# Gated cross-attention with a tree-routed feed-forward: work of one batch row placed among the score units of another, and spare products ahead of the slots

## What was changed

Five things are moved or added. (1) Transposes of x and the context and the q and k projections of row b+2 go from behind the units of row b to fixed places among them (after units 2, 6, 11, 18); only the v projection stays behind. (2) The second normalisation, transposes and node scores of row b-1 go among the units of row b; VectorE takes one of the normalisation's steps per unit. Row 3's stay behind. (3) The max units of the next row begin at unit 8 and are spread over the rest. (4) The small constants are loaded from ScalarE's queue, no longer from GpSimd's, and the first normalisation stands ahead of the waits for them. (5) Ahead of the slots TensorE waits for 12 of the first tree's 16 scatters and then issues 24 bf16 products of 512 columns (a matrix of ones by the one-hot leaf selection) into a bank that nobody reads then.

```diff
+EARLY, WARM = 12, 24
+MAX_FROM = 8
+LN_STEPS = 21
+LN_AT, X2T_AT, NODE_AT = 1, 30, 35
+XT_AT, CT_AT, Q_AT, K_AT = 2, 6, 11, 18
...
-        uses += front(0) + front(1) + [("a", ("m", 0))]
+        uses += front(0, ["xt", "ct", "q", "k", "v"]) + front(1, ["xt", "ct", "q", "k", "v"]) + [("a", ("m", 0))]
         for b in range(B):
-            uses += [("d", ("t", b, hg)) for hg in range(NG - 1)]
+            if b + 2 < B:
+                uses += front(b + 2, ["xt", "ct", "q"])
+            uses += [("d", ("t", b, 0))]
+            if b + 2 < B:
+                uses += front(b + 2, ["k"])
+            uses += [("d", ("t", b, 1))]
+            if b:
+                uses += scores(b - 1)
+            uses += [("d", ("t", b, NG - 2))]
             if b + 1 < B:
                 uses += [("a", ("m", b + 1))]
             uses += [("d", ("t", b, NG - 1))]
             if b + 2 < B:
-                uses += front(b + 2)
+                uses += front(b + 2, ["v"])
             uses += back(b)
+        uses += scores(B - 1)
...
+        def maxima_due(n):
+
+            return max(0, min(NU * NG, (n + 1 - MAX_FROM) * NU * NG // (NU * NG - MAX_FROM)))
...
             load_ctx(1)
-            bounce(0)
-            bounce(1)
+            bounce_out(0)
+            bounce_in(0)
+            bounce_out(1)
+            load_ctx(2)
+            bounce_in(1)
             load_minus_max(0)
...
-                    load_ctx(b + 2)
+                    bounce_out(b + 2)
+                if b + 3 < B:
+                    load_ctx(b + 3)
                 if b + 1 < B:
                     load_minus_max(b + 1)
                 if b + 2 < B:
-                    bounce(b + 2)
+                    bounce_in(b + 2)
...
+                    if i == 0:
+                        sp.wait_ge(xs_early, 16 * EARLY)
+                    sp.wait_ge(xs_out[i // PAIRS], 16 * (T - EARLY if i < PAIRS else T))
...
-            def small(dst, src):
...
+                            xs_early if s == 0 and t < EARLY else xs_out[s], 16)
...
-            act.wait_ge(small_in, 16 * SMALLS)
-            nc.scalar.activation(tg[:, :], gates[:, :], ACT.Tanh).then_inc(tanh_done, 1)
+            with nc.allow_non_contiguous_dma(reason="three vectors of 256 elements"):
+                act.dma_start(bias[:, 0, :], bq.rearrange("(a p) -> p a", p=P)).then_inc(bias_in, 16)
+                act.dma_start(bias[:, 1, :], bk.rearrange("(a p) -> p a", p=P)).then_inc(bias_in, 16)
+            def small(dst, src):
+                act.dma_start(dst, src).then_inc(small_in, 16)
+
+            small(gates[:, 0:1], g_x.to_broadcast([P, 1]))
+            small(gates[:, 1:2], g_f.to_broadcast([P, 1]))
...
+                        if b and NU * hg + u == X2T_AT + 2:
+                            evac(("x2t", b - 1, 0), XT[:, 0, :], ps_a[:, :])
+                        if b + 2 < B:
+                            if NU * hg + u == XT_AT + 2:
+                                evac_xt(b + 2)
+                            if NU * hg + u == CT_AT + 2:
+                                evac_ct(b + 2)
+                            if NU * hg + u == Q_AT + 2:
+                                evac_q(b + 2)
+                            if NU * hg + u == K_AT + 2:
+                                evac_k(b + 2)
...
+            def second_norm_pe(b):
...
-            front_pe(0)
-            front_pe(1)
+            for b in range(2):
+                turn_x(b)
+                turn_ctx(b)
+                project_q(b)
+                project_k(b)
+                project_v(b)
...
                     if n < NU * NG:
                         exp_unit(b, n)
-                        if b + 1 < B:
-                            max_unit(b + 1, n)
+                    if b + 1 < B:
+                        for m in range(maxima_due(n - 1), maxima_due(n)):
+                            max_unit(b + 1, m)
                     for hg, j in due.get(n, []):
                         pv(b, hg, j)
                     if n > NU and n % NU == PV_LAG + 2:
                         by_token(b, n // NU - 1)
+                    if b + 2 < B:
+                        if n == XT_AT:
+                            turn_x(b + 2)
+                        if n == CT_AT:
+                            turn_ctx(b + 2)
+                        if n == Q_AT:
+                            project_q(b + 2)
+                        if n == K_AT:
+                            project_k(b + 2)
+                    if b and n == X2T_AT:
+                        second_norm_pe(b - 1)
+                    if b and n == NODE_AT:
+                        node_scores_pe(b - 1)
                 if b + 1 < B:
                     minus_max(b + 1)
                 by_token(b, NG - 1)
                 if b + 2 < B:
-                    front_pe(b + 2)
+                    project_v(b + 2)
                 back_pe(b)
-
+            second_norm_pe(B - 1)
+            node_scores_pe(B - 1)
...
+            pe.wait_ge(xs_early, 16 * EARLY)
+            for _ in range(WARM):
+                nc.tensor.matmul(ps_pv[:, :], onesb[:, :], sel[:, 0:512], start=True, stop=True)
             pe.wait_ge(w1_in, 48)
             pe.wait_ge(leaf_ready, 1)
...
+            def second_norm(b, step):
+
+                if step < LN_STEPS:
+                    row_stats(TB * b, TB * (b + 1), step)
+                elif step < LN_STEPS + TB:
+                    ins = normed(TB * b + step - LN_STEPS)
+                    if step == LN_STEPS + TB - 1:
+                        ins.then_inc(xn_ready, 1)
...
-            dve.wait_ge(small_in, 16 * SMALLS)
+            dve.wait_ge(x_in[0], 16)
+            for step in range(LN_STEPS):
+                row_stats(0, TB, step)
+            norm_in(0)
+            dve.wait_ge(bias_in, 32)
             nc.vector.tensor_scalar(bias[:, 0, :], bias[:, 0, :], QSCALE[0], None, ALU.mult).then_inc(bias_done, 1)
             dve.wait_ge(bias_done, 1)
-            dve.wait_ge(x_in[0], 16)
-            row_stats(range(TB))
-            norm_in(0)
+            dve.wait_ge(small_in, 16 * SMALLS)
             evac(("w", 1), copy(WKT[:, :, :], wide))
             evac(("w", 3), copy(WOT[:, :, :], wide))
...
-                    if k < NU * NG and b + 1 < B:
-                        take_max(b + 1, k)
+                    if b + 1 < B:
+                        for m in range(maxima_due(k - 1), maxima_due(k)):
+                            take_max(b + 1, m)
                     if k > NU and k % NU == PV_LAG + 3:
                         normalise(b, k // NU - 1)
+                    if b + 2 < B:
+                        if k == XT_AT + 2:
+                            evac_xt(b + 2)
+                        if k == CT_AT + 2:
+                            evac_ct(b + 2)
+                        if k == Q_AT + 2:
+                            evac_q(b + 2)
+                        if k == K_AT + 2:
+                            evac_k(b + 2)
+                    if b:
+                        if LN_AT <= k:
+                            second_norm(b - 1, k - LN_AT)
+                        if k == X2T_AT + 2:
+                            evac(("x2t", b - 1, 1), copy(XT[:, 1, :], ps_d[:, :]))
+                        if k == NODE_AT + 2:
+                            evac_scores(b - 1)
                 if b + 1 < B:
                     split_max(b + 1)
                 normalise(b, NG - 1)
                 if b + 2 < B:
-                    evac_front(b + 2)
+                    evac_v(b + 2)
                 evac_back(b)
+            for step in range(LN_STEPS + TB):
+                second_norm(B - 1, step)
+            evac(("x2t", B - 1, 1), copy(XT[:, 1, :], ps_d[:, :]))
+            evac_scores(B - 1)
```

More of the change, by code:

```diff
@@ L206, in build @@
         small_in = sem("small_in")
+        bias_in = sem("bias_in")
         node_in = sem("node_in")
@@ L242, in build, with front, scores @@
             sem(n) for n in ("s_full", "s_max", "s_exp", "p_full", "p_free", "o_full", "out_ready"))
[L245 to L248, removed]
+        def front(b, names):
+            return [(bank, (name, b, m)) for name in names for m, bank in enumerate("dd" if name == "v" else "ad")]
         def back(b):
-            return [("a", ("aot", b, 0)), ("d", ("aot", b, 1)), ("d", ("o", b, 0)), ("d", ("o", b, 1)),
-                    ("a", ("x2t", b, 0)), ("d", ("x2t", b, 1)), ("d", ("n", b, 0))]
+            return [("a", ("aot", b, 0)), ("d", ("aot", b, 1)), ("d", ("o", b, 0)), ("d", ("o", b, 1))]
+        def scores(b):
+            return [("a", ("x2t", b, 0)), ("d", ("x2t", b, 1)), ("d", ("n", b, 0))]
         uses = [("a", ("w", 0)), ("d", ("w", 1)), ("a", ("w", 2)), ("d", ("w", 3)),
                 ("d", ("node", 0)), ("a", ("b1", 0))]
-        uses += front(0) + front(1) + [("a", ("m", 0))]
+        uses += front(0, ["xt", "ct", "q", "k", "v"]) + front(1, ["xt", "ct", "q", "k", "v"]) + [("a", ("m", 0))]
         for b in range(B):
```

(102 more changed lines are left out.)

21 lines of the change are left out of this document (11 added, 10 removed).

## The program it belongs to

```python
# x, ctx: (4, 512, 256) f32; 16 heads of 16; three trees (q, k, v) of depth 4: 16 leaves 256 -> 64 -> 256
def xattn(kv, q):                      # causal mask, biases on all projections
    qh, kh, vh = heads(q @ Wq.T + bq), heads(kv @ Wk.T + bk), heads(kv @ Wv.T + bv)
    attn = softmax(where(mask, qh @ kh.T * 16 ** -0.5, -inf))
    return merge(attn @ vh) @ Wo.T + bo
def tree(x):                           # walk the nodes by the sign of the score, then that leaf's MLP
    for _ in range(4):
        cur = 2 * cur + 1 + (x @ node_w[cur] + node_b[cur] >= 0)
    leaf = cur - 15
    return relu(x @ w1[leaf] + b1[leaf]) @ w2[leaf] + b2[leaf]
def ffn(x):
    q, k, v = tree_q(x), tree_k(x), tree_v(x)
    return softmax(q @ k.T / 16) @ v
x = x + tanh(g_xattn) * xattn(ctx, layernorm(x))
x = x + tanh(g_ffn) * ffn(layernorm(x))
```

## Where the time went without the edit

| what | before |
|---|---|
| median of 3 runs | 720.12 us |
| profiled execution, its own time | 721.73 us |
| its span | 720.0 us |
| TensorE busy | 552.9 us, 77% |
| VectorE busy | 300.4 us, 42% |
| ScalarE busy | 213.3 us, 30% |
| GpSimd busy | 162.1 us, 23% |
| share of TensorE in the chain that ended last | 71% |
| X loads from DRAM, median from issue to landing | 11.2 us |

### Profiler output for the unedited kernel

One profiled execution on the slowest core, in us unless ns is written; L12 is line 12 of the kernel. 1 busy time (PEld: TensorE's weight loads), 2 busy tenths in 40 slices (PEclk: granted clock), 3 DMA queues, 4 the chain that ended last, 5 costly groups with the idle time before them and its releaser, 6 DMA issues.

```text
span 720.0 us, 9549 instructions
## 1 busy us (share of the span) xinstructions
PE 552.9 (77%) x3088; PEld 351.5 (49%) x3088; DVE 300.4 (42%) x791; ACT 213.3 (30%) x430; POOL 162.1 (23%) x191
## 2 busy tenths in 40 slices
PE   1547777997599849984984206999999999965998
PEld 0323324554455426553543104776776777643666
DVE  0564785753576454764015711232232222212443
ACT  0102004651066303650660002333333333212332
POOL 7063400007000350000000073411343222470000
PEclk9998757999599986996897555555555555596999
DMA  7147828933800082006018025645656655431001
GB/s 226 32 130 160 193 44 287 310 119 119 174 1 2 25 193 49 3 4 175 1 40 140 0 102 175 192 146 168 188 183 181 171 160 160 125 104 35 22 31 44
DMA packets 63452, 82.99 MB, mean 115 GB/s; under 512 B 5820, under 2 KB 58537, under 8 KB 63209
## 3 DMA queue, kind: packets, MB, share of 16 engines
q1 hardware_dynamic: 58188, 69.43, 35.6%
q0 software_dynamic: 5216, 12.95, 5.6%
HBM read 55.20 MB, written 39.06 MB: 131 GB/s over the span
## 4 chain that ended last, share of the span: by engine, by line
PE 71%; DVE 15%; issue 4%; POOL 3%; another core or an unknown queue 2%; DMA 2%; ACT 2%; ACTq 0%; SPq 0%; DVEq 0%; POOLq 0%
PE ps_max L818 7%; PE ps_a L831 7%; PE ps_d L831 6%; PE ps_exp L694 6%; PE ps_max L674 6%; PE ps_exp L806 6%; PE ps_pv L712 5%; PE ps_max L859 4%; PE ps_d L620 3%; DVE MX L966 2%; PE ps_d L737 2%; PE ps_d L652 2%; PE ps_max L678 2%; PE ps_exp L699 2%
## 5 line engine op out<-in xcount | busy, mean ns | idle before, releaser
L966 DVE TENSOR_REDUCE MX<-ps_max 128x1 f32<-128x384 f32 (+3 forms) x176 | 108.2, 641 | 42.1 <-PE ps_max L678 40.5
L553 ACT ACTIVATE PT<-ps_exp 128x512 f32<-128x512 f32 (+1 forms) x176 | 94.8, 561 | 70.5 <-PE ps_exp L699 65.9
L476 POOL DMA_INDIRECT xs_dram<-XS,POSI x48 | 46.4, 967 | 226.8 <-DVE POSI L1100 150.3
L674 PE MATMUL ps_max<-QK 96*128 96x128 bf16 (+3 forms) x256 | 74.1, 346 | 4.6 <-DVE MX L966 3.2
L806 PE MATMUL ps_exp<-ident,PT 128*128 128x128 f32 x186 | 49.1, 417 | 30.0 <-DMA PT<-xs_dram 30.0
L694 PE MATMUL ps_exp<-QK 99*128 99x512 bf16 (+3 forms) x256 | 67.6, 323 | 4.1 <-DMA QK<-MT 4.1
L576 ACT ACTIVATE PT<-ps_exp 128x512 f32<-128x512 f32 (+1 forms) x48 | 28.0, 584 | 121.0 <-PE ps_exp L806 120.8
L806 PEld LDWEIGHTS ps_exp<-ident,PT 128*128 128x128 f32 x186 | 40.6, 228 | 43.5 <-issue 39.4
L448 POOL TENSOR_TENSOR Q<-Q,PARTS 128x512 f32<-128x512 f32 x16 | 18.5, 1154 | 187.1 <-ACT PARTS L510 186.2
L818 PE MATMUL ps_max<-PT 128*64 128x128 f32 x372 | 53.4, 431 | 1.0 <-ACT PT L576 0.7
L678 PE MATMUL ps_max<-maskb,identb 128*128 128x128 bf16 x256 | 49.2, 248 | 0.0
(11 more groups left out here) (182 smaller groups left out, 819.2 us busy)
## 6 DMA issues: line engine op xcount, KB each, us to landing
QK<-parts_dram SPq DMA_DIRECT2D x48, 256.0 KB, 7.2
PT<-xs_dram SPq DMA_DIRECT2D x45, 256.0 KB
ys_dram<-PARTS SPq DMA_DIRECT2D x45, 256.0 KB, 2.5
parts_dram<-PARTS SPq DMA_DIRECT2D x16, 384.0 KB, 2.5
xs_dram<-in_x_dram SPq DMA_DIRECT2D x3, 1920.0 KB, 26.0
X<-in_x_dram SPq DMA_DIRECT2D x4, 512.0 KB, 11.2
out_dram<-X SPq DMA_DIRECT2D x16, 128.0 KB, 1.7
XS<-in_ctx_dram SPq DMA_DIRECT2D x3, 512.0 KB, 5.6
```

Of the source, the lines that this page charges most:

```text
L476: nc.gpsimd.indirect_dma_start(out=xs_dram[s][:, :], out_offset=bass.IndirectOffsetOnAxis(ap=POSI[:, c:c + 1], axis=0), in_=XS[:, t, :], i ...
L553: nc.scalar.activation(PT[:, grp % 2, heads[0]:heads[-1] + 1, START[j]:START[j] + w], ps_exp[:, k % EXP_BANKS, 0:w * len(heads)].rearrange ...
L674: nc.tensor.matmul(ps[:, a, :], q_of(b, HG * hg + h, ROWS, P * i, P * (i + 1)), k_of(b, HG * hg + h, ROWS, 0, w), start=(a == 0), stop=Fal ...
L966: nc.vector.tensor_reduce(MX[:, b % 2, hg, i, heads[0]:heads[-1] + 1], ps_max[:, k % MAX_BANKS, 0:w * len(heads)].rearrange("p (h s) -> p ...
```

## Forecast, written ahead of the run

TensorE was taken to bound the score units and the slots, and to wait between the stages. Savings of 7 + 30 + 6 + 4 - 3 = 44 us gave 676 us, 8 times in 10 between 607 and 690.

## On the chip

The kernel now needs 8.4% less time.

The changed kernel takes 683.65 us, the median of 12 runs (656.87 to 692.24), the kernel before 720.23 us in 12 runs (717.75 to 721.73). The medians give 683.65 / 720.23 = 0.949. The ratio on record, 0.9164 with a 95% interval of 0.9135 to 0.9192, takes the shortest runs of the changed kernel alone.

A forecast was written before the change was run, and what follows sets the result against it.

The forecast's parts named there:

- The start, 7 us: Before row 0: the first normalisation waits for X loads (11.2 us), not the last small constant (17.7 us), saving about 7 us.
- Between the rows, 40 us less 3: Between output projections and next score units: 30 us from gaps, 6 from clock, 4 from fronts, less 3 us.
- 10 us for each of three gaps: Output projection to next score unit, 14.1 us: only some 4 us of work remains, saving 10 us, three times.
- 2 us after each for the low clock: Score units after each gap start at the low clock; an estimated 2 us saved each, 6 us in all.
- 2 us for each of two fronts: Around the fronts TensorE is busy 15.6 of 20 us; hiding waits saves about 2 us on each of two, 4 us.
- The 3 us set aside for these two: Among the score units: 3 us taken off the saving for ordered queues and the later maxima.
- The clock in the slots, one third for a held or partly held clock: Slots: the burst raises the clock, early idling probably lets it fall again; held or partly held, chance a third.
- The price of a held clock: Slots: with the clock held, DMA allows about 100 us in place of 176, and the kernel takes about 605 us.
- The predicted 676 us: Whole kernel: the expected time after 44 us of savings, with the burst's effect on the clock left open.
- The slower case: Score units: ordered queues stall three 43 us stages to 1.2 GHz for half their work, adding 60 us; slower 0.03.

## Afterwards

### Why the prediction was right about the direction and missed part of the size

The main cause of the faster time is the moved work: with the spare products ahead of the slots taken out, nine of ten runs took 691.3 to 697.0 us, and the six that ran beside the kernel before had a median of 693.76 us against its 721.4. In the profile of the changed kernel 30.2 us are gained up to the last output projection: 7.7 at the start and in row 0, 13.8 less idle time of TensorE between the rows, and 8.8 because the same products ran at a higher granted clock there. The second cause is the granted clock in the slots, the stage of the feed-forward's leaf products. It takes another 15 to 35 us off in some runs (six of the changed kernel's twelve took 657 to 677 us, the six others 690 to 692). That it lies in the slots is read from the mean clock of those runs and from traces of the kernel with spare products in its first pairs, since none of the six short runs was profiled.

**The start, 7 us: the size was right by luck.** It was said that the first normalisation no longer waits for the last small constant (17.7 us) but for the X loads (11.2 us, their median), which saves about 7 us. The normalisation begins 12.3 us earlier, at 5.62 us, since it needs only row 0's load. The last constant still lands at 17.2 us, and VectorE waits 4.6 us for it before it copies the first weights, at 17.33 us in place of 24.90. The 7.6 us gained are the length of the normalisation, which no longer stands behind that wait. The first output projection ends 7.7 us earlier.

**Between the rows, 40 us less 3: mis-sized, 22.5 us came.** Three terms stood there: 10 us for each of three gaps (TensorE idle and short work from a row's output projection to the next row's first score unit), 2 us after each for the low clock, 2 us for each of two fronts (the transposes and projections of a later row, moved among the score units). The front moved among the units of row 0 saved nothing: from the first score unit of row 0 to its output projection TensorE took 67.8 us before and 68.0 after. From row 1 to 2 and from 2 to 3 the gains were 10.0 and 12.2 us where 12 had been said for each. The sums came out near, the terms did not: idle time gave 4.5 and 8.4 us in place of 10, the higher clock 5.4 and 3.9 in place of 2.

From row 0 to row 1 it was 0.3 us where 14 had been said, and this is the term that failed. It priced VectorE's operations at the duration that they had in the gap. In the gap GpSimd was idle beside them; among the units of row 1 GpSimd splits row 3's projections and adds the output bias to two rows, and a small `tensor_tensor` takes 0.92 us in place of 0.15, the scaling of a tile up to 1.90 in place of 0.40. TensorE idled 14.8 us of this step before and 13.9 after: the wait of 7.9 us for the normalisation gave way to 6.4 us of waits for maxima and 1.4 for the normalised rows. Behind the longest of these waits the clock falls to 0.50 (at 192 to 199 and 213 to 220 us). With GpSimd's work for rows 2 and 3 left out, the scaling of a tile took 0.40 us each time, the step 73.7 us in place of 81.0, and the kernel 8.8 us less; each of its four runs was shorter than every run of the long group (690 to 697 us). So the contention with GpSimd is shown; of its size in this step some 3 us come at an equal clock, and the rest hangs on clock that is lost in most runs and not in all (one trace with GpSimd's work took 76.6 us at 0.98). The remaining 6 to 7 of the missing 14 us were not taken apart; ordered queues and the later beginning of the maxima are candidates, and no run varied either. The 3 us set aside for these two were too few if they are the cause.

The Trainium skill, "SBUF — State Buffer", section "Who interferes with whom", gives a mechanism: an operation of VectorE with two inputs in SBUF, or one in a two-port mode, shares a port pair with a GpSimd operation that reads SBUF, and whichever of the two comes second is blocked for the whole operation of the other, while `tensor_reduce` on trn2 never contends. The trace agrees: the operation of 0.92 us ended at 191.76 us, where GpSimd's beside it ended at 191.73, and the reductions of the maxima took 0.68 us beside GpSimd's work and 0.69 without it.

**The clock in the slots, one third for a held or partly held clock: it came in half of the runs, and the mechanism was right in part.** It was said that the burst (the 24 spare products ahead of the slots) raises the clock from its low level, 0.50 or 1.2 GHz, that idling in the first pairs probably lets it fall again, and that a held clock would bring about 605 us. The profile shows the first two: 2.4 GHz from 404 us, TensorE busy 7.1 of the 11 us after the burst, then 0.50 for 173 us. By its mean the clock held in part in six of twelve runs. The experiment that decides puts 32 spare products inside the first five pairs: all eight runs took 660.5 to 669.2 us, four with the burst and four without it. With the burst put alone into the kernel before, four runs took 718.2 to 721.8 us. So what the first pairs contain decides, and not the burst ahead of them. It is not idling alone: in a run without burst and spare products TensorE was busy 10.53 of the first 11 us of the slots and the clock stayed at 0.50, while with five spare products in the first pair it rose. Whether the spare products work by filling holes or by their kind was not separated. That the changed kernel had more short runs than the one without the burst (six of twelve, one of ten) may be an effect of the burst; it is not shown.

The price of a held clock, about 605 us (its own terms give 676 - 76 = 600), was too optimistic, since it assumed the whole stage. Pairs took 2.5 us in place of 3.9, near what had been worked out from the DMA share (0.86 then). But in both traces with spare products in the first pairs the clock fell at 480.6 us, over 70 us into the stage, beside pauses of ScalarE (3.3 and 4.9 us in one, 6.4 in the other), and stayed low to the end of the stage. Two such pauses, one in the first pairs and one in the middle of the stage, stand in the kernel before too (3.5 and 5.5 us). The rows name no cause for them, and no run tried one.

The Trainium skill, "TensorE: Matmul & The Clock Gate", Part 1, "What's actually happening", says that the clock knows two levels and goes to the full one after sustained work. The two levels agree with every row here. The second half does not hold throughout: from 418 to 591 us TensorE was busy 171.98 of 173 us and the clock stayed at 0.50, so the measurement decides.

**The predicted 676 us** was the likeliest case without a held clock, and that case came at 690 to 692 us, some 15 us later, nearly all of it by the step from row 0 to row 1. The median of all runs, 683.65 us, is nearer to 676, but by luck: it lies between the two groups, where no run was. The slower case, 736 us by ordered queues that drag three stages to 1.2 GHz for half of their work, did not come: one stage of three was at the low clock, for 14 of 81.6 us.

### What to carry to other kernels

When small VectorE operations move out of a gap into a busy loop, look up what GpSimd does there before pricing them at the duration that they had alone. A sum that comes out can hide terms that do not: read idle time and clock apart for each step. A stage that runs fully busy at the low clock can be one that would hold the high clock if it had it: look at its first iterations, and try spare products inside them before a warm-up ahead of them (here 664 us against 684 for the change with the warm-up alone). And where times of one kernel fall into two groups, list every run beside its mean clock, since a median alone says little.

### What the runs showed of the hardware that was not expected

- The slot stage can stay at either level: 171.98 of 173 us busy at 0.50 without rising, and 46.90 of 53 us busy at 1.00 without falling. Its first pairs did raise the clock at 443.0 us in the kernel before, for 3.4 us.
- Behind 10 us in which TensorE was busy 4.67 us, beside two pauses of ScalarE, the clock was low for the next 77 us.
- The kernel before can also be short, at a mean clock of 0.81 to 0.82 in place of 0.75 to 0.76: 690.46 and 694.18 us in two of the eighteen runs beside the experiments, the sixteen others at 719.2 to 722.6 us, and none of its twelve runs beside the changed kernel.
- Issuing the small loads from ScalarE's queue took 0.3 to 1.0 us of that queue each. The last of them still landed at 17.2 us, against 17.7 from GpSimd's queue.
